# Second attention: the reciprocal at the head of VectorE's slot, two banks for the projected output, output weights converted one head group ahead

### What does this kernel compute?

```python
qkv = (x1 @ qkv_w + qkv_b).reshape(Bc, Tc, 3, H, DH)
q, k, v = (qkv[:, :, 0], qkv[:, :, 1], qkv[:, :, 2])
attn = jnp.einsum('bthd,bshd->bhts', q, k) * scale
attn = jax.nn.softmax(attn, axis=-1)
attn_out = jnp.einsum('bhts,bshd->bthd', attn, v).reshape(Bc, Tc, INNER)
attn_out = attn_out @ out_w + out_b
x = x + gate1 * attn_out
```

### What does the change do?

In VectorE's slot i the reciprocal now comes first and is that of group i - 1. The gated additions move from the end of the slot to a place between the copy and o_lo, and one slot later. The projected output alternates between two banks, one for each half m of the features; the second is taken from the scores, which keep two of their three. The high and low output weights get two buffers each, and the weights of head groups 1 to 3 are converted at slots 14, 30 and 46 instead of 22, 38 and 54.

```diff
--- before.py
+++ after.py
@@ -1336,8 +1336,8 @@
     sb = lambda name, shape, dt=F32: ctx.enter_context(nc.sbuf_tensor(name, shape, dt))
     sem = lambda name: ctx.enter_context(nc.semaphore(name))
     HG, UNITS, GROUPS, AHEAD, PR = 4, 16, 64, 3, 4
-    ow_h = sb("ow_hi", [P, HG, D], F32R)
-    ow_l = sb("ow_lo", [P, HG, D], F32R)
+    ow_h = sb("ow_hi", [P, 2, HG, D], F32R)
+    ow_l = sb("ow_lo", [P, 2, HG, D], F32R)
     o_h = sb("o2_hi", [P, 2, HG, 512], F32R)
     o_l = sb("o2_lo", [P, 2, HG, 512], F32R)
     q_raw = sb("q2_raw", [P, AHEAD, HG, 4, BB, TB])
@@ -1360,8 +1360,8 @@
     y_full, y_out = sem("y_full2"), sem("y_out2")
     small_made, base_made = sem("small_made2"), sem("base_made2")
     bank = g.bank
-    SB, TBK, OB, YB = bank[0:3], bank[4:6], (bank[3], bank[6]), bank[7]
-    SLOTS = GROUPS + 6
+    SB, TBK, OB, YB = bank[0:2], bank[4:6], (bank[3], bank[6]), (bank[2], bank[7])
+    SLOTS = GROUPS + 7
     in_range = lambda v: 0 <= v < GROUPS
 
     with nc.Block() as block:
@@ -1392,10 +1392,10 @@
                 u, b = divmod(v, 4)
                 pe.wait_ge(q_turned, 4 * u + 4)
                 pe.wait_ge(d_k[u % AHEAD], 16 * (u // AHEAD + 1))
-                if v >= 3:
-                    pe.wait_ge(p_ready, v - 2)
+                if v >= 2:
+                    pe.wait_ge(p_ready, v - 1)
                 for h in range(HG):
-                    last = M.matmul(SB[v % 3][:, T * h:T * h + T], q2[:, u % 2, h, b, :],
+                    last = M.matmul(SB[v % 2][:, T * h:T * h + T], q2[:, u % 2, h, b, :],
                                     k2[:, u % AHEAD, h, :, b, :], start=True, stop=True)
                 last.then_inc(s_full, 1)
 
@@ -1422,12 +1422,12 @@
                 if half == 0:
                     pe.wait_ge(ol_ready, 4 * u + 4)
                     pe.wait_ge(owl_ready, u // 4 + 1)
-                    if 2 * u + m:
-                        pe.wait_ge(y_out, 2 * u + m)
+                    if u:
+                        pe.wait_ge(y_out, 2 * u + m - 1)
                 ms = slice(P * m, P * m + P)
                 for h in (2 * half, 2 * half + 1):
                     for w, (sh, mv) in enumerate(((ow_h, o_h), (ow_h, o_l), (ow_l, o_h))):
-                        last = M.matmul(YB[:, :], sh[:, h, ms], mv[:, u % 2, h, :], start=(h == 0 and w == 0),
+                        last = M.matmul(YB[m][:, :], sh[:, u // 4 % 2, h, ms], mv[:, u % 2, h, :], start=(h == 0 and w == 0),
                                         stop=(h == HG - 1 and w == 2))
                 if half:
                     last.then_inc(y_full, 1)
@@ -1448,12 +1448,11 @@
             A = nc.scalar
 
             def convert(hg):
-                if hg:
-                    act.wait_ge(y_full, 8 * hg)
-                else:
-                    act.wait_ge(g.d_ow, 16)
+                if hg >= 2:
+                    act.wait_ge(y_full, 8 * (hg - 1))
+                act.wait_ge(g.d_ow, 16)
                 for c in range(2):
-                    A.activation(ow_h[:, 2 * c:2 * c + 2, :], g.ow_raw[:, 4 * hg + 2 * c:4 * hg + 2 * c + 2, :],
+                    A.activation(ow_h[:, hg % 2, 2 * c:2 * c + 2, :], g.ow_raw[:, 4 * hg + 2 * c:4 * hg + 2 * c + 2, :],
                                  ACT.Copy).then_inc(owh_ready, 1)
 
             def turn(u, h):
@@ -1473,7 +1472,7 @@
                         act.wait_ge(t_full, i - PR + 1)
                         act.wait_ge(inv_ready, i - PR + 1)
                     for h in range(HG):
-                        last = A.activation(prob[:, i % PR, h, :], SB[i % 3][:, T * h:T * h + T], ACT.Exp,
+                        last = A.activation(prob[:, i % PR, h, :], SB[i % 2][:, T * h:T * h + T], ACT.Exp,
                                             bias=neg_max[:, i % PR, h:h + 1], accum_out=sums[:, i % PR, h:h + 1])
                     last.then_inc(p_ready, 1)
                 if i < GROUPS - 4:
@@ -1486,8 +1485,8 @@
                         act.wait_ge(y_full, 2 * (u - 1))
                     A.activation(o_h[:, u % 2, :, T * b:T * b + T],
                                  OB[v % 2][:, :].rearrange("p (h t) -> p h t", h=HG), ACT.Copy).then_inc(oh_ready, 1)
-                if i in (22, 38, 54):
-                    convert((i - 6) // 16)
+                if i in (14, 30, 46):
+                    convert((i + 2) // 16)
 
         @block.vector
         def _(dve):
@@ -1497,17 +1496,23 @@
                 for c in range(2):
                     dve.wait_ge(owh_ready, 2 * hg + c + 1)
                     hs = slice(2 * c, 2 * c + 2)
-                    last = V.tensor_tensor(ow_l[:, hs, :], g.ow_raw[:, 4 * hg + 2 * c:4 * hg + 2 * c + 2, :],
-                                           ow_h[:, hs, :].bitcast(F32), SUB)
+                    last = V.tensor_tensor(ow_l[:, hg % 2, hs, :], g.ow_raw[:, 4 * hg + 2 * c:4 * hg + 2 * c + 2, :],
+                                           ow_h[:, hg % 2, hs, :].bitcast(F32), SUB)
                 last.then_inc(owl_ready, 1)
 
             convert(0)
             for i in range(SLOTS + 1):
+                if in_range(i - 1):
+                    v = i - 1
+                    dve.wait_ge(p_ready, v + 1)
+                    if v >= PR:
+                        dve.wait_ge(pn_ready, v - PR + 1)
+                    V.reciprocal(inv[:, v % PR, :], sums[:, v % PR, :]).then_inc(inv_ready, 1)
                 if in_range(i):
                     dve.wait_ge(s_full, i + 1)
                     if i >= PR:
                         dve.wait_ge(p_ready, i - PR + 1)
-                    V.tensor_reduce(neg_max[:, i % PR, :], SB[i % 3][:, :].rearrange("p (h k) -> p h k", h=HG),
+                    V.tensor_reduce(neg_max[:, i % PR, :], SB[i % 2][:, :].rearrange("p (h k) -> p h k", h=HG),
                                     op=ALU.max, axis=AX_X, negate=True).then_inc(max_ready, 1)
                 if in_range(i - 2):
                     v = i - 2
@@ -1515,6 +1520,18 @@
                     if v >= 2:
                         dve.wait_ge(o_full, v - 1)
                     V.tensor_copy(probT[:, v % 2, :], TBK[v % 2][:, :]).then_inc(t_out, 1)
+                u, part = divmod(i - 8, 4)
+                if 0 <= u < UNITS and part % 2 == 1:
+                    m = part // 2
+                    dve.wait_ge(y_full, 2 * u + m + 1)
+                    dve.wait_ge(base_made, C)
+                    if u >= 4:
+                        dve.wait_ge(y_out, 2 * (u - 4) + m + 1)
+                    for k in range(BB):
+                        b = BB * (u % 4) + k
+                        last = V.scalar_tensor_tensor(g.x2[:, m, b, :], YB[m][:, T * k:T * k + T],
+                                                      g.ada[:, 2 * C + m, b:b + 1], g.x2[:, m, b, :], MUL, ADD)
+                    last.then_inc(y_out, 1)
                 if in_range(i - 3):
                     v = i - 3
                     u, b = divmod(v, 4)
@@ -1522,25 +1539,8 @@
                     V.tensor_tensor(o_l[:, u % 2, :, T * b:T * b + T],
                                     OB[v % 2][:, :].rearrange("p (h t) -> p h t", h=HG),
                                     o_h[:, u % 2, :, T * b:T * b + T].bitcast(F32), SUB).then_inc(ol_ready, 1)
-                if in_range(i):
-                    dve.wait_ge(p_ready, i + 1)
-                    if i >= PR:
-                        dve.wait_ge(pn_ready, i - PR + 1)
-                    V.reciprocal(inv[:, i % PR, :], sums[:, i % PR, :]).then_inc(inv_ready, 1)
-                u, part = divmod(i - 7, 4)
-                if 0 <= u < UNITS and part % 2:
-                    m = part // 2
-                    dve.wait_ge(y_full, 2 * u + m + 1)
-                    dve.wait_ge(base_made, C)
-                    if u >= 4:
-                        dve.wait_ge(y_out, 2 * (u - 4) + m + 1)
-                    for k in range(BB):
-                        b = BB * (u % 4) + k
-                        last = V.scalar_tensor_tensor(g.x2[:, m, b, :], YB[:, T * k:T * k + T],
-                                                      g.ada[:, 2 * C + m, b:b + 1], g.x2[:, m, b, :], MUL, ADD)
-                    last.then_inc(y_out, 1)
-                if i in (22, 38, 54):
-                    convert((i - 6) // 16)
+                if i in (14, 30, 46):
+                    convert((i + 2) // 16)
 
         @block.gpsimd
         def _(pool):
```

### What did one profiled run look like?

The page is one execution under the profiler, slowest core; times in us unless marked ns, Lnnn a source line. Parts: engine busy times, 40 slices in busy tenths (PEclk is TensorE's granted clock), DMA queues, the critical chain, the costliest instruction groups (busy, mean ns, idle before and its releaser), DMA issues. The chain is left out here.

```text
span 1746.9 us, 47635 instructions
## 1 busy us (share of the span) xinstructions
PE 1397.5 (80%) x16714; PEld 1071.3 (61%) x16714; DVE 1227.8 (70%) x6993; ACT 827.1 (47%) x3110; POOL 315.7 (18%) x616
## 2 busy tenths in 40 slices
PE   6889874445589969995998977888888589999865
PEld 4377643334456646663666866777776367777764
DVE  4357769999999999998995215555554556676754
ACT  3557843332445454554553226555553644444322
POOL 1015521111211121112111022222220301111110
PEclk8979995555579968996998979999999698989855
DMA  3000000110013202320335569566521300000000
GB/s 128 0 1 2 2 22 29 50 50 2 2 62 110 92 32 82 109 92 14 103 107 193 196 205 284 153 167 189 158 84 49 85 1 3 3 12 6 15 15 14
DMA packets 102839, 127.64 MB, mean 73 GB/s; under 512 B 6109, under 2 KB 79433, under 8 KB 97353
## 3 DMA queue, kind: packets, MB, share of 16 engines
q1 hardware_dynamic: 102128, 122.46, 22.6%
q0 software_dynamic: 272, 2.10, 0.6%
q10 hardware_dynamic: 200, 0.05, 0.0%
HBM read 70.06 MB, written 54.53 MB: 71 GB/s over the span
## 5 line engine op out<-in xcount | busy, mean ns | idle before, releaser
L999 PE MATMUL bank<-s_tanh_hi,coup_hi 128*128 128x16 f16 x2048 | 136.6, 176 | 164.3 <-ACT s_tanh_hi L989 163.0
L999 PEld LDWEIGHTS bank<-s_tanh_hi,coup_hi 128*128 128x128 f16 x2048 | 90.3, 102 | 267.2 <-ACT s_tanh_hi L989 262.6
L1476 ACT ACTIVATE prob<-bank,neg_max 128x128 f32<-128x128 f32 x256 | 90.7, 366 | 123.2 <-DVE neg_max L1510 123.2
L910 POOL TENSOR_SCALAR s_p_scaled<-s_p 128x32 f32<-128x32 f32 x128 | 37.5, 293 | 577.1 <-DVE s_p L893 556.0
L999 PE MATMUL bank<-s_tanh_lo,coup_hi 128*128 128x16 f16 x2048 | 136.0, 176 | 2.2
L989 ACT ACTIVATE s_tanh_hi<-s_s 128x32 f16<-128x32 f32 x256 | 58.7, 229 | 163.1 <-DVE s_s L827 158.8
L1522 DVE TENSOR_TENSOR o_lo<-bank,o_hi 128x512 fp32r<-128x512 f32 x64 | 44.3, 692 | 120.8 <-ACT o_hi L1487 120.8
L999 PE MATMUL bank<-s_tanh_hi,coup_lo 128*128 128x16 f16 x2048 | 127.2, 171 | 0.0
L659 PE MATMUL bank<-x_hi,w_hi 128*128 128x512 f32 x256 | 120.6, 471 | 2.5 <-DVE x_lo L1169 2.5
L999 PEld LDWEIGHTS bank<-s_tanh_lo,coup_hi 128*128 128x128 f16 x2048 | 89.1, 101 | 33.1 <-DVE s_tanh_lo L821 0.8
L1756 PE MATMUL bank<-h_hi,w_h_hi 128*128 128x16 f16 x1536 | 91.2, 172 | 21.6 <-DVE h_hi L1974 21.6
(11 more groups left out here) (307 smaller groups left out, 4457.4 us busy)
## 6 DMA issues: line engine op xcount, KB each, us to landing
queries<-tile_stage SPq DMA_DIRECT2D x64, 256.0 KB, 2.3
keys<-tile_stage SPq DMA_DIRECT2D x64, 256.0 KB, 2.3
values<-tile_stage SPq DMA_DIRECT2D x64, 256.0 KB, 2.4
q_raw<-queries SPq DMA_DIRECT2D x16, 1024.0 KB, 9.7
k<-keys SPq DMA_DIRECT2D x16, 1024.0 KB, 12.0
v<-values SPq DMA_DIRECT2D x64, 256.0 KB, 6.4
x<-in_L_cond_qkv_w_dram SPq DMA_DIRECT2D x6, 1024.0 KB, 5.0
x_tok<-in_x_dram SPq DMA_DIRECT2D x4, 512.0 KB, 5.6
```

The costliest lines, as they stand in the source:

```text
L910: G.tensor_scalar(p_scaled, p, P_IN_P, None, MUL).then_inc(pool_done, 1)
L999: ins = nc.tensor.matmul(coupled[:, B * m:B * m + B], w[:, o:o + P], th[:, B * c:B * c + B], start=(first and c == 0 and m == 0), stop=(la ...
L1476: last = A.activation(prob[:, i % PR, h, :], SB[i % 3][:, T * h:T * h + T], ACT.Exp, bias=neg_max[:, i % PR, h:h + 1], accum_out=sums[:, i ...
```

### What were the times without the change?

| | before |
|---|---|
| time, median of 3 runs | 1752.91 us (1749.85 to 1754.81) |
| profiled execution: its time, its span | 1748.66 us, 1746.9 us |
| mean granted TensorE clock over the span | 0.841 |
| busy over the span: PE, DVE, ACT, POOL | 1397.5, 1227.8, 827.1, 315.7 us |
| busy in 1200 to 1240 us: PE, DVE, ACT, POOL | 33.21, 22.85, 22.40, 9.20 of 40.00 us |
| first to last exponential of the second attention (line 1476) | 1042.0 to 1323.2 us |
| that line's idle time before it, waiting for the row maximum | 123.2 us |
| idle time of VectorE before o_lo (line 1522), waiting for o_hi | 120.8 us |

### Did it help?

Run time went down by 1.8%.

The changed kernel takes 1721.14 us (median of 4 runs, 1717.91 to 1725.3) against 1753.29 us of the kernel before (4 runs beside it): a ratio of 0.9822, 95% interval 0.9802 to 0.9841, or 32 us less. The prediction was 1720.

The account below looks back on a forecast made before the run. The prediction took a ring of VectorE and ScalarE in the second attention as the bound. Additions (28 us), the stage's end (2.6) and early conversion (some 2), together 33, gave 1752.9 - 33 = 1720 us, range 1714 to 1732.

Parts of the forecast that it names:

- The ring sets the pace: Second attention: VectorE and ScalarE, not TensorE, set the slot time, 4.95 us with gated additions, about 3.94 without.
- 28 additions in slots of the ring: Second attention: 28 of 32 additions lie in ring slots; moving them into VectorE's idle time saves 28 x 1.01 = 28 us.
- TensorE fits: Second attention: TensorE needs 3.61 us for a slot without a wait, so it fits with 0.3 us to spare.
- Two score banks cost nothing: Second attention: scores wait for exponentials of two groups before, which end earlier than TensorE arrives, so no cost.
- 2.6 us at the end of the stage: End of second attention: the last two projections each waited 1.31 us for the bank of y, about 2.6 us to gain.
- The early conversion: Second attention: removes TensorE's waits for the weights and perhaps a clock fall after one at 1140 us, some 2 us.
- The feared way: Second attention: TensorE granted 0.58 of its clock; 1794 us if half of 64 slots ran so; chance of slower 0.04.

### Why was the prediction right?

The main cause: the four gated additions, 1.01 us in every second slot, were taken out of a closed ring of VectorE and ScalarE (row maximum, exponentials, q, o_hi, o_lo, next row maximum) and put into time in which VectorE waited anyway, and the second bank for y kept TensorE from waiting for them there. With the additions put back between o_lo and the next row maximum, and all else as changed, the kernel took 1749.1 us beside 1751.5 of the kernel before; with them moved it takes 1721.1 beside 1753.3.

The steps of the prediction, one by one:

- **The ring sets the pace, though TensorE is the busiest engine.** Right. The kernel before had a row maximum about every 4.95 us in slots with additions and every 3.95 in slots without, while TensorE needed 3.61 us. After the change both kinds of slot take 3.93 to 3.98 us, but for the first slots, the three with a conversion (5.14) and the last three. In that ring the waits of VectorE for ScalarE and of ScalarE for VectorE are not spare: each engine waits while the other does its share. Only work that fits beside the other's share is free, which is why the additions cost 1.01 us after o_lo and nothing before it.
- **28 additions in slots of the ring, 28 us.** Right: 28 x 1.01 = 28.3 of the 31.4 us that were saved between the first and the last row maximum.
- **TensorE fits, with 3.61 us of work in a slot of 3.94.** Right, with one spot where it did not: in the last slots, where ScalarE has no q left to do, the ring would take 3.43 us, as a slot without additions did there before, and TensorE's 3.61 sets the pace. That gives back about 0.5 us.
- **Two score banks cost nothing.** Right for the stage: TensorE waited 2.2 us in all for exponentials, and only in the first slots.
- **2.6 us at the end of the stage, where the last two projections had each waited 1.31 us for the one bank of y.** Right; it was 2.3 us there (21.98 to 19.65).
- **The early conversion is worth some 2 us by TensorE's waits and the clock.** The size came out by luck, the cause did not. Four slots behind two of the three conversions had been long in the kernel before (4.90, 5.47, 4.90 and 5.43 us, against 3.97 and 4.97 elsewhere), with the granted clock at 0.56 to 0.58 in the first two and as low as 0.50 in the others; these 2.8 us are gone. But with the conversion put back to its late place and one buffer they were gone as well: 249.2 us from first to last row maximum against 248.7, with waits for the weights of 1.00 us instead of 2.67. And with the early conversion kept, but the additions put back, the clock did fall, to 0.50 in places. The step that failed is the one that tied the clock's fall to the place of the conversion. What keeps the clock up in the changed stage (1.00 from 1060 to 1320 us, against 0.97 before) is not settled.
- **The feared way, a clock granted at 0.58 for long stretches,** did not come: the granted clock was 1.00 from 1060 to 1320 us.

What the prediction said too little about is the second bank. It counted the bank for the end of the stage, 2.6 us, and took the move of the additions as the gain. With one bank and the additions moved, the kernel took 1752.9 us, no gain at all: TensorE waited about 1.5 us per projection for the additions, which now end later in the slot, its scores came late, and the row maximum waited 0.98 us for them, so that a slot with additions took 5.00 us. Neither the move alone nor the bank alone (with the early conversion) is worth more than a few us; together they are worth 32.

The Trainium skill says in Perfetto Trace Analysis, section Matmuls, that independent matmul groups should rotate through PSUM banks so that their evacuation overlaps with the next group. The run with one bank and the additions moved agrees: 48.2 us of TensorE's waits for the additions in 31 projections, and all of the gain. The Trainium skill, in the same page's section Optimization Strategy, takes a gap that repeats on the engine that should be saturated as a sign that there may not be enough PSUM or SBUF. That was so here, but mending it without moving the additions gave 0.16% (a ratio of 0.9984, interval 0.9970 to 0.9999), since the gap was not in the ring.

The reciprocal's new place changed nothing in an ordinary slot: o_lo, the reciprocal and the next row maximum follow each other in both traces. It had no run of its own, but the kernel with the additions put back kept it and took 1749.1 us, so that no gain of its own shows.

Of the 31.0 us by which the two profiled spans differ, 31.4 + 2.3 + 0.7 were won up to the end of the second attention, and 3.4 lost in the unchanged GRU scan, where 44 us from the same point on ran at a granted clock of 0.74 instead of 0.88. That the median came within 1.2 us of the forecast is partly luck: the four runs lie between 1717.9 and 1725.3 us.

### What carries over to other kernels?

Where two in-order engines hand work to each other once per loop, add up the ring (each engine's work from the hand-over it waits for to the one it gives), not the busy times: an operation inside the ring costs its full length, and the same operation put where its engine waits for the other costs nothing. Moving an operation later in the slot also moves the moment at which its buffer comes free, so look for who waits on that buffer before the move; here the second bank (with the early conversion) was worth about 2 us with the old order, and by itself 32 with the new one. A wait removed from an engine outside the ring, though the busiest, does not shorten the loop: of 27.6 us freed on TensorE, 16 reappeared at its wait for q.

### What did the runs show of the hardware?

From the same point of the unchanged GRU scan on, 44 us were granted a clock of 0.88 in one execution and 0.74 in another, which fell 3.4 us behind, so parts of a kernel that a change does not touch can differ by 0.2% of the time between executions. In the second attention, idle time of TensorE of 2.28 us in front of one group of scores (changed kernel, after a conversion) was followed by a granted clock of 1.00, while in the kernel before it stood at 0.56 after a wait of 2.67 us for the converted weights. It fell after two of the three such waits there. With the additions put back, the 4 us behind a wait for q were granted 0.57 in one place, after 1.93 us of waiting, and 1.00 in another, after 3.12 us. So in these runs the length of the wait alone does not tell.
